# Five small operations of the expert lookup moved from VectorE to GpSimd and ScalarE

## What was changed

The gate product and the residual sum (`s1 * gate`, `x1 + s1`), the differences of neighbouring key numbers (`rise`) and the scores below the best (`e`) go from VectorE's list into GpSimd's. The conversion of the key numbers to 16-bit floats (`key`) goes into ScalarE's list ahead of the widening of the rises. Two counters, `c_key` and `c_below`, order the new hand-overs.

```diff
--- before.py
+++ after.py
@@ -1382,7 +1382,9 @@
     c_S = Count(mem, "sims_copied", 1)
     c_val = Count(mem, "keys_found", 1, 1)
     c_top = Count(mem, "pairs_found", 1, 1)
-    c_rise = Count(mem, "rises_given", 1, 1)
+    c_key = Count(mem, "keys_converted", 1)
+    c_rise = Count(mem, "rises_given", 1)
+    c_below = Count(mem, "scores_below_best", 1)
     c_wide = Count(mem, "rises_widened", 1)
     c_e = Count(mem, "weights_exponential", 1)
     c_dec = Count(mem, "choice_decoded", 1, 1)
@@ -1555,6 +1557,9 @@
                     wait(act, c_wt, i - 1, 1)
                     nc.scalar.copy(whT[:, :], ps_w).then_inc(c_wh.sem, 1)
                 if keys:
+                    wait(act, c_val, i, 1)
+                    nc.scalar.copy(key[:, :, 1:, :].rearrange("p s a h -> p s h a"),
+                                   idx[:, :, :].rearrange("p (s h) a -> p s h a", s=2)).then_inc(c_key.sem, 1)
                     wait(act, c_rise, i, 1)
                     nc.scalar.copy(m.steps[:, :, :, :].rearrange("p s a (h k) -> p (s a h) k", k=TOP),
                                    rise[:, :, :, :].rearrange("p s a h -> p (s a h)").unsqueeze(2).broadcast_to(
@@ -1569,7 +1574,7 @@
                 if ahead:
                     copy_sims(i + 1)
                 if keys:
-                    wait(act, c_top, i, 1)
+                    wait(act, c_below, i, 1)
                     nc.scalar.activation(e[:, :, :], e[:, :, :], ACT.Exp).then_inc(c_e.sem, 1)
                 if finish:
                     wait(act, c_o, i - 2, 1)
@@ -1584,9 +1589,24 @@
             def step(i, peeled):
                 keys, spread, finish, ahead, close = stages(i, peeled)
                 if close:
+                    wait(pool, c_oc, i - 3, 1)
+                    wait(pool, c_rows, i - 3, 32)
+                    nc.gpsimd.tensor_tensor(s1[:, :], s1[:, :], gate[:, :], ALU.mult).then_inc(c_fin.sem, 1)
+                    wait(pool, c_fin, i - 3, 1)
+                    nc.gpsimd.tensor_tensor(x1[:, :], x1[:, :], s1[:, :], ALU.add).then_inc(c_fin.sem, 1)
+                if keys:
+                    wait(pool, c_key, i, 1)
+                    nc.gpsimd.tensor_tensor(rise[:, :, :, :], key[:, :, 1:, :], key[:, :, 0:TOP, :],
+                                            ALU.subtract).then_inc(c_rise.sem, 1)
+                if close:
                     wait(pool, c_fin, i - 3, 2)
                     pool.dma_start(out_t[:, bass.ds(i - 3, 1), :], x1[:, :]).then_inc(c_k.sem, 16)
-
+                if keys:
+                    wait(pool, c_top, i, 1)
+                    nc.gpsimd.tensor_tensor(e[:, :, :], best[:, :, :], best[:, :, 0:1].broadcast_to([P, PH, TOP]),
+                                            ALU.subtract).then_inc(c_below.sem, 1)
+
+            pool.wait_ge(zeroed, 1)
             run(pool, step)
 
         @block.vector
@@ -1595,7 +1615,6 @@
             vec.sem_inc(c_val.sem, 1)
             vec.sem_inc(c_top.sem, 1)
             vec.sem_inc(c_dec.sem, 1)
-            vec.sem_inc(c_rise.sem, 1)
             vec.sem_inc(c_w.sem, c_w.credit)
             v.memset(key[:, :, 0, :], 0.0).then_inc(zeroed, 1)
             vec.wait_ge(zeroed, 1)
@@ -1617,7 +1636,7 @@
                 wait(vec, c_second, i, 1)
                 v.tensor_scalar(high[:, :], ps_t[:, 2, :], float(JJ), None, ALU.is_ge).then_inc(c_high.sem, 1)
 
-            def find(i, fill, split_before, gated, added):
+            def find(i, fill, split_before):
 
 
 
@@ -1642,18 +1661,12 @@
                     last = v.max_index(out=idx[:, g, 8:16], in_max=val[:, g, 8:16], in_values=S[:, g, :])
                 ch.link(last)
                 vec.sem_inc(c_val.sem, 1)
-                gated()
-                ch.start(v.tensor_copy(key[:, :, 1:, :].rearrange("p s a h -> p s h a"),
-                                       idx[:, :, :].rearrange("p (s h) a -> p s h a", s=2)))
                 for a, n, rows in ((0, 16, 1), (1, 8, 1), (2, 5, 1), (3, 4, 1), (4, 3, 1), (5, 2, 3), (8, 1, 8)):
                     o = cand[:, :, FIRST[a]:FIRST[a] + n * rows].rearrange("p h (r n) -> p h r n", n=n)
                     last = v.tensor_tensor(
                         o, val[:, 0:PH, a:a + rows].unsqueeze(3).broadcast_to([P, PH, rows, n]),
                         val[:, PH:, 0:n].unsqueeze(2).broadcast_to([P, PH, rows, n]), ALU.add)
                 ch.link(last)
-                v.tensor_tensor(rise[:, :, :, :], key[:, :, 1:, :], key[:, :, 0:TOP, :],
-                                ALU.subtract).then_inc(c_rise.sem, 1)
-                added()
                 split_before()
                 vec.sem_inc(gates, 1)
                 for h in range(PH):
@@ -1673,7 +1686,6 @@
                 for h in range(PH):
                     last = v.max_index(out=pos[:, h, 8:16], in_max=best[:, h, 8:16], in_values=cand[:, h, :])
                 ch.link(last)
-                v.tensor_tensor(e[:, :, :], best[:, :, :], best[:, :, 0:1].broadcast_to([P, PH, TOP]), ALU.subtract)
                 ch.link(v.tensor_copy(pos16[:, :].rearrange("p (h k) -> p h k", h=PH), pos[:, :, :]))
                 vec.sem_inc(c_top.sem, 1)
 
@@ -1721,16 +1733,7 @@
                             [P, P // 4, P // RL, RL]), ALU.is_equal)
                 last.then_inc(c_ab.sem, 1)
 
-            def apply_gate(i):
-                wait(vec, c_oc, i, 1)
-                wait(vec, c_rows, i, 32)
-                v.tensor_tensor(s1[:, :], s1[:, :], gate[:, :], ALU.mult).then_inc(c_fin.sem, 1)
-
-            def add_residual(i):
-                wait(vec, c_fin, i, 1)
-                v.tensor_tensor(x1[:, :], x1[:, :], s1[:, :], ALU.add).then_inc(c_fin.sem, 1)
-
-            WEIGH, FIND, SPREAD = 2, 13, 2
+            WEIGH, FIND, SPREAD = 2, 12, 2
             FILLED = 4
 
             def part(f, tile, base, links, *more):
@@ -1745,17 +1748,13 @@
                 full = WEIGH + FIND + SPREAD
                 base = 0 if isinstance(i, int) and i == 0 else i * full - SPREAD
                 fill = lambda g: apply(i - 2, g, g + 1) if finish else None
-                gated = lambda: apply_gate(i - 3) if close else None
-                added = lambda: add_residual(i - 3) if close else None
                 split_before = lambda: split(i - 1) if spread else None
                 if keys:
-                    base = part(find, i, base, FIND, fill, split_before, gated, added)
+                    base = part(find, i, base, FIND, fill, split_before)
                     fill(FILLED)
                     base = part(weigh, i, base, WEIGH, fill)
                     fill(NP - 1)
                 else:
-                    gated()
-                    added()
                     split_before()
                     for g in range(NP):
                         fill(g)
```

## The computation

```python
q = (gate @ wq.T).reshape(B, N, 2, HEADS, DIM_KEY).transpose(2, 0, 1, 3, 4)   # gate = rmsnorm(x)
sim = jnp.einsum('pbnhd,hkpd->pbnhk', q, keys)            # 64 keys, 2 halves, 8 heads
sx, ix = jax.lax.top_k(sim[0], 16)
sy, iy = jax.lax.top_k(sim[1], 16)
all_scores = (sx[..., :, None] + sy[..., None, :]).reshape(B, N, HEADS, 256)
all_indices = (ix[..., :, None] * 64 + iy[..., None, :]).reshape(B, N, HEADS, 256)
scores, pk = jax.lax.top_k(all_scores, 16)
indices = jnp.take_along_axis(all_indices, pk, axis=-1)
h = jnp.einsum('bnd,bnhkd->bnhk', xn, table_down[indices])
h = gelu(h) * softmax(scores)
out = jnp.einsum('bnhk,bnhkd->bnd', h, table_up[indices])
...
x = x + s * silu(out)
```

## Where the time went without the edit

| what | value |
|---|---|
| time, median of 3 runs | 4512.21 us (4507.92 to 4512.35) |
| the profiled execution's time, and its span | 4514.92 us, 4513.2 us |
| 3160 to 4460 us (1300 us of the lookup): TensorE busy | 1137.06 us |
| VectorE busy there | 1228.92 us |
| ScalarE busy there | 469.67 us |
| GpSimd busy there | 14.09 us |
| TensorE's granted clock there | 0.89 of full speed |

### Its profile

The page is one execution under the profiler, slowest core; times in us unless marked ns, Lnnn a source line. Parts: engine busy times, 40 slices in busy tenths (PEclk is TensorE's granted clock), DMA queues, the critical chain, the costliest instruction groups (busy, mean ns, idle before and its releaser), DMA issues. The chain is left out here.

```text
span 4513.2 us, 89939 instructions
## 1 busy us (share of the span) xinstructions
PE 3879.9 (86%) x31231; PEld 2437.4 (54%) x31231; DVE 3405.1 (75%) x11060; ACT 2012.8 (45%) x2321; POOL 120.9 (3%) x142
## 2 busy tenths in 40 slices
PE   5899456999989998999899995589888898888988
PEld 4788342333333333333333334488777787777878
DVE  4122455877778787878787872999999999999995
ACT  2011121576666666666667660233433333333332
POOL 0200220000000000000000000000000000000000
PEclk8799777999999999999999996699989899898889
DMA  2588524001010101010101004000000000000000
GB/s 104 195 293 294 197 90 106 1 1 17 1 18 1 17 1 18 1 17 1 17 1 17 1 1 158 7 12 12 17 12 12 12 12 16 13 12 12 12 13 14
DMA packets 95356, 197.83 MB, mean 44 GB/s; under 512 B 16193, under 2 KB 75881, under 8 KB 81769
## 3 DMA queue, kind: packets, MB, share of 16 engines
q1 hardware_dynamic: 84448, 168.40, 12.1%
q0 software_dynamic: 4608, 12.59, 0.8%
q10 hardware_dynamic: 6048, 13.63, 0.8%
HBM read 154.74 MB, written 39.85 MB: 43 GB/s over the span
## 5 line engine op out<-in xcount | busy, mean ns | idle before, releaser
L1070 DVE TENSOR_REDUCE mxc<-sq 128x1 f32<-128x512 f32 (+2 forms) x2394 | 1441.0, 642 | 396.7 <-PE sq L1116 294.7
L999 ACT ACTIVATE pT<-st,abias_pair 128x1024 f32<-128x1024 f32 (+1 forms) x1159 | 1179.8, 1064 | 588.5 <-PE st L1131 441.4
L1116 PE MATMUL sq<-ka,qa 128*128 128x512 f16 (+2 forms) x2394 | 868.2, 373 | 98.7 <-DVE mxc L1070 33.4
L1116 PEld LDWEIGHTS sq<-ka,qa 128*128 128x128 f16 x2394 | 231.6, 97 | 932.2 <-DVE mxc L1070 814.9
L1131 PE MATMUL st<-qa,ka 128*128 128x512 f16 (+1 forms) x2318 | 680.1, 369 | 23.2 <-issue 22.9
L1151 PE MATMUL o<-pT,vpair 128*32 128x512 f32 (+1 forms) x4624 | 594.7, 584 | 0.0
L1529 PE MATMUL ps_up<-arena,G 128*128 128x256 f32 x2048 | 478.3, 397 | 25.1 <-DVE G L1703 25.1
L1488 PE MATMUL ps_down<-xh_t,arena 128*128 128x128 f32 x4096 | 471.7, 276 | 5.6 <-ACT G L1552 5.6
L1488 PEld LDWEIGHTS ps_down<-xh_t,arena 128*128 128x128 f32 x4096 | 465.6, 192 | 13.1 <-ACT G L1552 11.5
L1529 PEld LDWEIGHTS ps_up<-arena,G 128*128 128x128 f32 x2048 | 406.3, 200 | 87.6 <-DVE G L1703 28.5
L1577 ACT ACT_TABLE_LOAD x32 | 41.1, 1283 | 637.7 <-PE ps_up L1529 637.7
(11 more groups left out here) (250 smaller groups left out, 4290.2 us busy)
## 6 DMA issues: line engine op xcount, KB each, us to landing
w<-in_w SPq DMA_DIRECT2D x80, 1024.0 KB
kq<-halves SPq DMA_DIRECT2D x8, 1024.0 KB, 3.9
ka<-kq SPq DMA_DIRECT2D x54, 128.0 KB
qa<-kq SPq DMA_DIRECT2D x54, 128.0 KB
sorted_x<-blank SPq DMA_DIRECT2D x5, 1024.0 KB, 9.0
xs<-sorted_x SPq DMA_DIRECT2D x40, 128.0 KB
sorted_y<-y ACTq DMA_DIRECT2D x40, 128.0 KB, 1.7
x_rows<-in_x SPq DMA_DIRECT2D x4, 1024.0 KB, 9.8
```

The lines of the kernel that those rows point to most:

```text
L999: nc.scalar.activation(pT[s % 4][:, :, q0:], st[:, s % 2, :, q0:], ACT.Exp, bias=abias[u][:, hd, kt:kt + 1]).then_inc(c_exp.sem, 1)
L1070: nc.vector.tensor_reduce(mxc[:, hd, a, k:k + 1], sq[:, n % 2, 0:w], AXX, ALU.max).then_inc(c_max.sem, 1)
L1116: last = mm(sq[:, n % 2, 0:w], m.qa[uu][hd][:, q:q + P], m.ka[uu][:, k * QB:k * QB + w], start=True, stop=(k < b))
```

## A guess before measuring

VectorE was taken to bound the lookup: 2.17 us a step off it, 69 us over 32 steps if the only bound. Keeping 1.5 to 1.8 us a step, 48 to 58 us, less a few, gave 4460 us, between 4436 and 4494.

## Measured

The edit hardly moved the run time (-0.19%).

The kernel after the change takes 4504.28 us (median of 20 runs, 4498.82 to 4509.92) against 4512.34 us before (20 runs). The ratio is 0.9981, with a 95% interval of 0.9975 to 0.9988: faster by about 8 us, or 0.19%, where 52 us were forecast; the prediction gave "within 0.2%" a chance of 0.05. The profiled execution after the change took 4506.31 us, with a span of 4504.6 us.

The account below looks back on a forecast made before the run.

Parts of the forecast that it names:

- within 0.2%: Whole kernel: the outcome that the time stays within 0.2% of before, chance 0.05; faster had 0.87, slower 0.08.
- VectorE bounds the lookup: Lookup, 3160 to 4460 us: VectorE busy 1228.92 of 1300 us, TensorE 1137.06; a step takes about 51 us.
- the loop: Behind wlX, from up-projection round to up-projection: ScalarE's part moves forward a little, by less than VectorE's 2.17 us.
- 1.5 to 1.8 us a step: Each lookup step: the part of VectorE's 2.17 us taken as kept, 48 to 58 us in all.
- The five durations: Off VectorE each step: gate 0.43 us, key conversion 0.74, rises 0.29, residual 0.42, scores below the best 0.29; together 2.17.
- The hand-over through ScalarE and GpSimd: Losing case: slow on GpSimd, rises 2 us later, wlX 0.9 us past the comparison's old time; 4541 us; slower, chance 0.08.

## Review

### Why the prediction was wrong

The main cause: TensorE's clock. The change shortens a step only where the up-projection runs at 2.4 GHz, and after it fewer steps do. Of 29 steps, 17 had the short up-projection (14.1 us) before and 8 after; such a step went from 51.29 to 49.66 us. The others, whose up-projection starts at 1.2 GHz and takes 15.7 to 17.0 us, take 51.83 us before and 51.81 after. With matmuls added that keep TensorE active through its waits, the changed kernel's clock stayed at full speed, all 29 steps took 49.6 us, and the time fell from 4504.28 to 4460.53 us; such matmuls added to the kernel before left it at 4511.55 us. The mean clock did not fall with the change (0.89 of full speed before, 0.90 after); the low clock falls on the up-projection in more steps.

Point by point:

- VectorE bounds the lookup: right only for the steps at full clock. With the clock held up, the step is 51.20 us without the change and 49.60 with it. In a step with the long up-projection, a loop sets the length: up-projection, down-projection, turning of the choice, ScalarE's wide copies, of which wlX is the last, sum of offsets, picked weights, next up-projection. There the sum of offsets starts 0.14 us after ScalarE ends wlX, both before and after the change, and apart from the first step such a step takes 35.4 to 35.8 us more than its up-projection in both kernels. VectorE's freed time only becomes waiting: after the change it waits there about 1 us for the turned choice and 1.1 us for the sum of offsets.
- The prediction saw the loop, and the nine of 25 steps that waited for wlX before the change. The failed step is the sentence that 1.5 to 1.8 us a step are kept, "48 to 58 us": it took one step at full clock for all 32. All the twelve steps with the long up-projection already had that 0.14 us between wlX and the sum, where the others had about 1.06 us, so they had nothing to gain. That was to be read from the kernel before.
- The number 1.5 to 1.8 us itself holds for the steps that it was read from: 1.64 us. Twenty-nine such steps would be 47.5 us. Twelve steps that could gain nothing take 20 us of it, and nine more steps that moved to the long kind, at 51.81 less 49.66 us each, take 19 us. That leaves about 8.5 us; the 29 steps together measure 8.8 us less (1493.91 us before, 1485.15 after).
- The reason given for that number was wrong. The five durations add up to 2.17 us, and the prediction held the rest back for the loop through wlX. At full clock the loop does not hold VectorE back: in the changed kernel with the added matmuls, VectorE takes up the sum of offsets without a wait, 0.75 us after the sum's end (from 3551.97 plus 1.00 us to 3553.72).

```profile
3551.97 1.00 PE L1527 MATMUL ps_turn<-past,scaled 128*128 128x128 f16 x15
...
3553.72 0.28 DVE L1712 CAST off<-ps_turn 128x128 f16<-128x128 f32 x1
```

  Instead the five durations overlap with those of their neighbours, and their starts in the kernel before show it:

```profile
3415.50 1.21 DVE L1650 TENSOR_TENSOR cand<-val 128x128 f32<-128x128 f32 x7
...
3417.29 0.28 DVE L1618 TENSOR_SCALAR high<-ps_turn 128x128 f16<-128x128 f32 x1
...
3424.66 0.22 DVE L1677 CAST pos<-pos 128x128 f16<-128x128 uint32 x1
```

  The conversion started at 3415.17 and the pair sums started at 3415.50, so 0.74 us of duration held a place of 0.33 us. From start to start, the gate takes 0.34 us, the conversion 0.33, the rises 0.21 (3416.74 to 3416.95), the residual 0.34 and the scores below the best 0.21 (3424.45 to 3424.66): 1.43 us for 2.17. A shorter idle time before the pair sums (0.33 to 0.15 us) and a shorter group of them (1.24 to 1.02 us) add 0.40, and a comparison that became longer, 1.225 to 1.472 us, takes 0.25 back. That makes 1.58 us, by this reckoning, beside 1.60 measured at full clock. The shorter group belongs to the conversion: with the conversion and the rises back on VectorE, and the other three still off it, the pair sums took 1.22 us again, so the conversion's place is about 0.2 us more than its distance of starts.
- The hand-over through ScalarE and GpSimd, which the prediction named as the way in which the change could lose, costs little, though the estimate of it was off. The prediction had the rises, and with them ScalarE's widening, come about 1 us earlier. In a step with the short up-projection the widening starts 32.08 us after the up-projection's start, 32.30 us before the change: 0.22 us earlier. In the long steps it starts later, 33.7 to 34.5 us after the up-projection's start against 32.3 to 32.9, since the conversion (1.34 us) stands in ScalarE's list behind a copy that waits for the down-projection, and GpSimd's rises (0.62 us) follow it. In such steps ScalarE had a wait before rowX, 1.90 us in the step before the change that is shown here, and the hand-over takes its place in the step after the change, the second pair of rows:

```profile
3623.39 3.61 ACT L1559 COPY steps<-rise 128x4096 f16<-128x4096 f16 x1
3628.90 1.87 ACT L1564 CAST rowX<-ps_turn 128x2048 f16<-128x2048 f32 x1 [1.90 <-PE ps_up L1511]
...
3414.41 3.60 ACT L1564 COPY steps<-rise 128x4096 f16<-128x4096 f16 x1 [0.73 <-POOL rise L1599]
3417.92 1.86 ACT L1569 CAST rowX<-ps_turn 128x2048 f16<-128x2048 f32 x1
```

  So in nearly all long steps wlX ends 26.15 us after the up-projection's end, against 26.08 before the change. With the conversion and the rises put back on VectorE it is 26.08 us again, but the kernel took 4506.58 us, no faster than with the whole change.

The clock's fall belongs to a wait: TensorE does 0.01 us of work in the 3.30 us before the sum of offsets, and the granted clock goes from 1.00 to 0.50 in or after it, in the kernel before as well. The Trainium skill (TensorE: Matmul & The Clock Gate, Part 1) says that the array's clock is throttled unless activity releases it, and its section on oscillation describes a wait inside a loop that makes the next block of work start slow each time round. The trace agrees: 0.90 of full clock from 3160 to 4460 us after the change, and 1.00 with the added matmuls. What stays open is why the clock comes back just before the up-projection in some steps and inside it in others, and so why nine more steps are of the long kind after the change. The waits ahead of the sum are alike in two such steps (3.30 and 3.25 us); in the second the clock came back while weights were picked, with TensorE busy for 0.96 of 2 us, and fell again before the up-projection. No run here moved the waits alone.

### What to carry to other kernels

Before a change is costed on an engine that looks saturated, group the steps by the length of a fixed piece of TensorE work and look at the granted clock of the long ones: a step that is long because of the clock may end on another chain and gain nothing. Shortening one engine's list also moves the waits of TensorE, and the low clock may then fall on the heaviest matmuls: here on the up-projection of 12 of 29 steps before the change and of 21 after it. So a change that takes 1.6 us from a step at full clock was worth 8 us in 32 steps, and 51 us once unread matmuls filled the waits of both kernels. Cost a moved operation by the distance from its start to the next one's start, not by its duration, and look whether the next one is slowed by it too.

### What the runs showed of the hardware that was not expected

Small VectorE operations without a wait between them overlap: five durations of 2.17 us took 1.43 us from start to start. On ScalarE the conversion of 128x256 numbers from uint32 to f16, in another order, took 1.34 us, while the gate's 128x256 f32 took 0.38 us there.

VectorE's comparison (128x2048, f16) took 1.472 us in all three kernels that have the subtraction of scores on GpSimd, and 1.225 us in the two that do not; in the timeline after the change it starts 0.01 us after that subtraction, which takes 0.39 us. The Trainium skill (SBUF — State Buffer, SBUF: two separate sides) says that a VectorE operation with two SBUF inputs and a GpSimd operation that reads SBUF block each other, and the one that starts second waits. The 0.25 us agree with it in sign, and are less than the 0.38 us for which the subtraction still ran; no run here separates the two operations in time.
